# Tile 0's convolution taps and silus move from the preparation to the last feed-forward layer, and the first weights' high parts to VectorE

### What is the reference?

```python
def silu(x): return x * sigmoid(x)

x = hidden                                   # 2048 tokens x 256
xn = layernorm(x)
# the mixer: 4096 inner columns, 64 heads of 64, state 128, chunks of 128
z, xbc, dt = split(xn @ W_in)
xbc = silu(causal_conv4(xbc, conv_w) + conv_b)       # 4 taps per column
xs, B, C = split(xbc)
dt = softplus(dt + dt_bias)
y = ssd(xs, dt, A, B, C) + D * xs
y = rmsnorm(y * silu(z)) * norm_w
mixed = y @ W_out
# the feed-forward net: six layers, hidden width 1024
f = xn
for i in range(6):
    f = gelu(f @ W1[i].T + B1[i]) @ W2[i].T + B2[i] + f
    if i < 5: f = layernorm(f) * LN_G[i] + LN_B[i]
out = x + mixed + f
```

### What does the change do?

- Preparation: x and z of tile 0 are only projected there and copied out raw; z's projections no longer wait for the taps. ScalarE's casts of the second weight (w2) go between the copies of raw x. VectorE makes the high parts of the first weight (w1), before the dt rows; GpSimd's low parts follow that order.
- Last feed-forward layer: in block 1 ScalarE copies raw x to a buffer that the layer norms no longer use and makes the first tap; VectorE makes taps 1 to 3 in six later slots, 1024 columns at a time; behind the last slot ScalarE makes the silus of x and z.
- Start of the mixer: the loads of the units of tile 0 and of tile 2's taps wait for these taps.
- End: the last token copy stands ahead of two others in ScalarE's list, two of the closing row updates stand ahead of the second half of the mean squares, and the result is stored in eight pieces instead of four.

Cut to its core (`tile0` holds the former `xt0` and `zt0`, and the taps; its passing around is left out):

```diff
--- before.py
+++ after.py
@@ -251,7 +255,7 @@
             sp.dma_start(wraw[:], w_xz[0]).then_inc(w_in, 16)
-            sp.dma_start(conv[:], conv_par[0]).then_inc(conv_in, 16)
+            sp.dma_start(tile0.conv, conv_par[0]).then_inc(conv_in, 16)
             sp.dma_start(first.raw[:], w1[0][:, 0:KD * HID]).then_inc(first.loaded, 16)
@@ -283,6 +287,12 @@
             pool.memset(ones[:], 1.0).then_inc(ones_set, 1)
+            for j in range(KH):
+                pool.wait_ge(first.hi_done, j + 1)
+                hj = slice(j * P, (j + 1) * P)
+                pool.tensor_tensor(first.lo[:, :, hj], w1tiles[:, :, hj],
+                                   first.hi[:, :, hj].bitcast(F32),
+                                   ALU.subtract).then_inc(first.split, 1)
@@ -293,20 +303,14 @@
             for j in range(KH):
-                pool.wait_ge(first.hi_done, j + 1)
-                hj = slice(j * P, (j + 1) * P)
-                pool.tensor_tensor(first.lo[:, :, hj], w1tiles[:, :, hj],
-                                   first.hi[:, :, hj].bitcast(F32),
-                                   ALU.subtract).then_inc(first.split, 1)
+                pool.wait_ge(second.hi_done, j + 1)
+                pool.tensor_tensor(second.lo[:, j, :], second.raw[:, j, :], second.hi[:, j, :].bitcast(F32),
+                                   ALU.subtract).then_inc(second.split, 1)
             for b in range(NB):
...
                                    ALU.add).then_inc(tokpar_done, 1)
-            for j in range(KH):
-                pool.wait_ge(second.hi_done, j + 1)
-                pool.tensor_tensor(second.lo[:, j, :], second.raw[:, j, :], second.hi[:, j, :].bitcast(F32),
-                                   ALU.subtract).then_inc(second.split, 1)
@@ -363,8 +367,14 @@
                 project_first(0, b)
+            for b in range(2):
+                pe.wait_ge(x_raw_done, b + 1)
+                project_first(KD, b)
             for s in range(4):
                 g(s)
+            for b in range(2, NB):
+                pe.wait_ge(x_raw_done, b + 1)
+                project_first(KD, b)
             for b in range(NB):
@@ -376,12 +386,8 @@
                 last.then_inc(tr_done, 1)
-            for b in range(NB):
-                if b % 2 == 0:
-                    g(4 + b)
-                    g(5 + b)
-                pe.wait_ge(stages.conv_done, b + 1)
-                project_first(KD, b)
+            for s in range(4, NSEQ):
+                g(s)
@@ -392,6 +398,11 @@
+            def z_raw(k):
+                act.wait_ge(stages.pz_done, k + 1)
+                act.copy(tile0.z[:, k * BLK:(k + 1) * BLK], bank[(6, 7, 0, 1)[k]][:]
+                         ).then_inc(z_raw_done, 1)
@@ -402,7 +413,6 @@
             act.copy(whi[:].rearrange("p k m -> p (k m)"), wraw[:]).then_inc(w_hi_done, 1)
-            act.wait_ge(first.loaded, 32)
             act.wait_ge(consts_in, 48)
@@ -425,17 +435,16 @@
-                    act.wait_ge(conv_in, 16)
+                    act.wait_ge(second.loaded, 16)
                     for k in range(NB):
                         act.wait_ge(stages.px_done, k + 1)
-                        act.activation(xt0[:, k * BLK:(k + 1) * BLK], bank[(6, 7, 0, 1)[k]][:],
-                                       ACT.Identity, bias=conv[:, TAPS:TAPS + 1],
-                                       scale=conv[:, TAPS - 1:TAPS]).then_inc(stages.conv0_done, 1)
+                        act.copy(tile0.x[:, k * BLK:(k + 1) * BLK], bank[(6, 7, 0, 1)[k]][:]
+                                 ).then_inc(x_raw_done, 1)
+                        for j in (2 * k, 2 * k + 1):
+                            act.copy(second.hi[:, j, :], second.raw[:, j, :]).then_inc(second.hi_done, 1)
                 if n == NB + 2:
-                    for j in range(KH):
-                        hj = slice(j * P, (j + 1) * P)
-                        act.copy(first.hi[:, :, hj], w1tiles[:, :, hj]).then_inc(first.hi_done, 1)
+                    for k in range(2):
+                        z_raw(k)
                 act.wait_ge(conv_done, n + 1)
@@ -445,24 +454,14 @@
                                bias=tiny[0:HD, :]).then_inc(logdt_done, 1)
+            for k in range(2, NB):
+                z_raw(k)
             act.wait_ge(xn_out, 16 * NB)
...
                          ).then_inc(tr_copied, 1)
-            for b in range(NB):
-                act.wait_ge(stages.conv_done, b + 1)
-                x = xt0[:, b * BLK:(b + 1) * BLK]
-                act.activation(x, x, ACT.Silu).then_inc(stages.x_done, 1)
-                if b == 1:
-                    act.wait_ge(second.loaded, 16)
-                    for j in range(KH):
-                        act.copy(second.hi[:, j, :], second.raw[:, j, :]).then_inc(second.hi_done, 1)
-            for b in range(NB):
-                act.wait_ge(stages.pz_done, b + 1)
-                act.activation(zt0[:, b * BLK:(b + 1) * BLK], bank[(6, 7, 0, 1)[b]][:],
-                               ACT.Silu).then_inc(stages.z_done, 1)
@@ -512,15 +511,6 @@
-            def first_taps(pair):
...
-                done = [stages.conv0_done, stages.tap1_done, stages.tap2_done, stages.conv_done]
-                for k in range(1, TAPS):
-                    for b in (2 * pair, 2 * pair + 1):
-                        dve.wait_ge(done[k - 1], b + 1)
-                        conv_tap(dve, xt0[:, b * BLK:(b + 1) * BLK], bank[(6, 7, 0, 1)[b]][:],
-                                 conv[:, TAPS - 1 - k:TAPS - k], k).then_inc(done[k], 1)
@@ -537,6 +527,10 @@
             lo_part(NB - 1)
+            dve.wait_ge(first.loaded, 32)
+            for j in range(KH):
+                hj = slice(j * P, (j + 1) * P)
+                dve.tensor_copy(first.hi[:, :, hj], w1tiles[:, :, hj]).then_inc(first.hi_done, 1)
             for b in range(NB):
@@ -556,10 +550,8 @@
             decays(3)
-            first_taps(0)
             masked_g(2)
             masked_g(3)
-            first_taps(1)
             for s in range(4, NSEQ):
@@ -704,11 +696,12 @@
         sp.wait_ge(handover.transposed, KD * NB * (NL - 1))
-        load_units(0)
         feed.rows_out(sp, 0)
         load_w(2)
+        feed.back(sp, 2)
+        sp.wait_ge(conv_done, NB)
+        load_units(0)
         sp.dma_start(conv[:, 0], conv_par[2]).then_inc(conv_in[0], 16)
-        feed.back(sp, 2)
         feed.rows_out(sp, 1)
@@ -742,11 +735,11 @@
         sp.dma_start(fin, tiled(dram.fin)).then_inc(fin_in, 16)
-        for b in range(NB):
-            sp.wait_ge(out_rows, TPB * (b + 1))
-            sp.dma_start(tiled(out)[:, b * TPB:(b + 1) * TPB, :],
-                         acc[:, b * TPB:(b + 1) * TPB, :]).then_inc(out_done, 16)
-        sp.wait_ge(out_done, 16 * NB)
+        for k in range(2 * NB):
+            sp.wait_ge(out_rows, 2 * (k + 1))
+            sp.dma_start(tiled(out)[:, 2 * k:2 * k + 2, :], acc[:, 2 * k:2 * k + 2, :]
+                         ).then_inc(out_done, 16)
+        sp.wait_ge(out_done, 32 * NB)
@@ -1033,12 +1026,15 @@
             silu_x(c, 3)
+            if c == NCT - 1:
+                copy_tokens(c, 3)
             high(c, 0)
...
             high(c, 1)
-            copy_tokens(c, 3)
+            if c < NCT - 1:
+                copy_tokens(c, 3)
             silu_z(c + 1, 1)
@@ -1061,6 +1057,7 @@
             dve.wait_ge(handover.transposed, KD * NB * (NL - 1))
+            dve.wait_ge(conv_done, NB)
             dve.memset(floor[:, 0:1], -CAP).then_inc(floor_set, 1)
@@ -1164,9 +1161,11 @@
             if c + 1 == NCT + 1:
+                finish(0)
+                finish(1)
                 mean_squares(1)
-                for k in range(NB):
-                    finish(k)
+                finish(2)
+                finish(3)
             gate(c + 1, 0)
@@ -1256,6 +1255,8 @@
+        x_raw = u[:].rearrange("p b t d -> p (b t d)")
+        x_raw_copied = sem("x_raw_copied")
         w1tiles = w1raw[:].rearrange("p (k m) -> p k m", k=KD)
@@ -1584,6 +1585,17 @@
+            def tile0_first_tap(k):
+                cols = slice(k * BLK, (k + 1) * BLK)
+                if k == 0:
+                    act.wait_ge(scaled_done, NB * (NL - 1))
+                    act.wait_ge(tr_done, KD * NB * (NL - 1))
+                act.copy(x_raw[:, cols], tile0.x[:, cols]).then_inc(x_raw_copied, 1)
+                act.wait_ge(x_raw_copied, k + 1)
+                act.activation(tile0.x[:, cols], x_raw[:, cols], ACT.Identity,
+                               bias=tile0.conv[:, TAPS:TAPS + 1],
+                               scale=tile0.conv[:, TAPS - 1:TAPS]).then_inc(stages.conv0_done, 1)
@@ -1606,6 +1618,8 @@
                     w2_hi(l + 1, j)
+                if last and b == 1 and j % 2:
+                    tile0_first_tap(j // 2)
                 if j in (3, 6) and before(l, b):
@@ -1618,6 +1632,13 @@
             slots(step)
+            for b in range(NB):
+                cols = slice(b * BLK, (b + 1) * BLK)
```

(28 more changed lines are left out.)

### What did one profiled run look like?

One profiled execution on the slowest core, in us unless ns is written; L12 is line 12 of the kernel. 1 busy time (PEld: TensorE's weight loads), 2 busy tenths in 40 slices (PEclk: granted clock), 3 DMA queues, 4 the chain that ended last, 5 costly groups with the idle time before them and its releaser, 6 DMA issues.

```text
span 1446.7 us, 27134 instructions
## 1 busy us (share of the span) xinstructions
PE 1402.9 (97%) x9432; PEld 1194.0 (83%) x9432; DVE 1171.0 (81%) x2366; ACT 1180.2 (82%) x1973; POOL 1074.8 (74%) x754
## 2 busy tenths in 40 slices
PE   6699999999999999999999999999999999999996
PEld 5589899899898998986888888888888888888885
DVE  7848687787787877368989889898989899898984
ACT  5778879798887888559889888888888888888882
POOL 3547777677677777336888889787888888797886
PEclk9899999999999999999999999999999999999998
DMA  5078466484764754834425344343544444443533
GB/s 200 15 223 290 157 224 194 123 263 129 220 195 141 235 159 150 283 93 139 141 94 144 120 111 145 119 150 98 161 110 130 118 144 122 109 148 115 156 93 126
DMA packets 120952, 220.17 MB, mean 152 GB/s; under 512 B 21040, under 2 KB 41776, under 8 KB 119216
## 3 DMA queue, kind: packets, MB, share of 16 engines
q1 hardware_dynamic: 120816, 218.44, 48.9%
HBM read 157.57 MB, written 60.82 MB: 151 GB/s over the span
## 4 chain that ended last, share of the span: by engine, by line
PE 88%; ACT 4%; DVE 1%; issue 1%; POOL 1%; DVEq 0%; ACTq 0%; POOLq 0%
PE mix_pab L572 24%; PE mlp_p L572 17%; PE mix_py L863 12%; PE mlp_p L1515 6%; PE mlp_p L1517 6%; PE mlp_p L1516 6%; PE mix_pt L841 5%; PE mix_po L883 4%; PE mix_po L884 4%; PE mix_po L885 4%; PE mlp_p L1501 1%; ACT mlp_p L1540 1%; ACT mlp_unit L1585 1%; ACT L1540 0%; ACT mlp_hhi L1544 0%
## 5 line engine op out<-in xcount | busy, mean ns | idle before, releaser
L770 POOL TENSOR_TENSOR mix_dec<-mix_dec,gmat 128x768 f32<-128x768 f32 x192 | 352.9, 1853 | 167.3 <-ACT mix_dec L970 104.8
L1082 DVE SCALAR_TENSOR_TENSOR mix_dec<-mix_srow,tokpar,mix_floor 128x128 f32<-128x128 f32 (+1 forms) x768 | 236.1, 372 | 0.0
L1515 PE MATMUL mlp_p<-w2hi,mlp_hhi 128*128 128x256 f32 x768 | 220.6, 287 | 1.2 <-DVE mlp_u L1646 1.2
L1517 PE MATMUL mlp_p<-w2hi,mlp_hlo 128*128 128x256 f32 x768 | 216.8, 282 | 0.0
L1516 PE MATMUL mlp_p<-w2lo,mlp_hhi 128*128 128x256 f32 x768 | 216.7, 282 | 0.0
L1540 ACT ACTIVATE mlp_p<-mlp_p,mlp_b1c 128x512 f32<-128x512 f32 x192 | 127.5, 664 | 96.3 <-PE mlp_p L572 95.8
L572 PE MATMUL mix_pab<-xhi,mix_whi 128*128 128x512 f32 x496 | 204.2, 412 | 1.3 <-DVE mix_xt L588 1.1
L572 PE MATMUL mix_pab<-xhi,mix_wlo 128*128 128x512 f32 x496 | 196.9, 397 | 0.0
L572 PE MATMUL mix_pab<-xlo,mix_whi 128*128 128x512 f32 x496 | 196.0, 395 | 0.0
L863 PE MATMUL mix_py<-mix_dec,mix_xtok 128*64 128x256 f32 (+1 forms) x2048 | 189.0, 332 | 3.7 <-ACT mix_xtok L1003 2.7
L1634 DVE TENSOR_TENSOR mlp_hlo<-mlp_p,mlp_hhi 128x512 fp32r<-128x512 f32 x192 | 128.7, 682 | 75.2 <-ACT mlp_hhi L1544 75.2
(11 more groups left out here) (149 smaller groups left out, 3764.4 us busy)
## 6 DMA issues: line engine op xcount, KB each, us to landing
mix_srow<-cs_rows SPq DMA_DIRECT2D x192, 256.0 KB, 4.8
dec_units<-mlp_unit SPq DMA_DIRECT2D x64, 384.0 KB, 4.2
mix_dec<-dec_units SPq DMA_DIRECT2D x32, 768.0 KB, 8.3
mlp_srow<-cs_rows SPq DMA_DIRECT2D x64, 256.0 KB, 6.2
mlp_wraw<-w_xz SPq DMA_DIRECT2D x31, 256.0 KB, 3.2
w_split<-mlp_bhi SPq DMA_DIRECT2D x31, 256.0 KB, 2.1
w_split<-mlp_wraw SPq DMA_DIRECT2D x31, 256.0 KB, 2.6
mix_whi<-w_split SPq DMA_DIRECT2D x31, 256.0 KB, 4.7
```

The costliest lines, as they stand in the source:

```text
L770: pool.tensor_tensor(d, d, g, ALU.mult).then_inc(g_done, 1)
L1082: last = dve.scalar_tensor_tensor(ring(c, b)[:, s, h, k], srow[:, b, h, i], tokpar[:, tile, HPT * c + h:HPT * c + h + 1], floor[:, 0:1].br ...
L1515: pe.matmul(dst, hhi[:, j, k], w2hi[:, j, :], start=(j == 0 and t % 2 == 0), stop=False)
L1517: last = pe.matmul(dst, hlo[:, j, k], w2hi[:, j, :], start=False, stop=(j == KH - 1 and t % 2 == 1))
```

### How fast was the old version?

| | before |
|---|---|
| time, median of 3 runs | 1448.52 us (1448.21 to 1450.05) |
| the profiled execution, its own time | 1448.53 us |
| its span | 1446.7 us |
| PE busy | 1402.9 us (97%) |
| VectorE (DVE) / ScalarE (ACT) / GpSimd (POOL) busy | 1171.0 / 1180.2 / 1074.8 us |
| PE busy from 14.0 to 73.2 us (end of the preparation) | 45.18 of 59.20 us |
| PE busy from 73.2 to 600 us (feed-forward layers) | 525.49 of 526.80 us |
| PE busy from 640 to 680 us (start of the mixer) | 35.14 of 40.00 us |
| PE busy from 1390 to 1447 us (end) | 44.74 of 57.00 us |

### What happened to the run time?

Run time stayed within half a per cent, down by 0.44%.

| | before | after |
|---|---|---|
| time, median | 1448.41 us (1447.78 to 1450.05, 5 runs) | 1442.57 us (1440.13 to 1443.56, 5 runs) |
| ratio to before | | 0.9956, 95% interval 0.9943 to 0.9970 |
| the profiled execution, its own time | 1448.53 us | 1442.24 us |
| its span | 1446.7 us | 1440.5 us |
| first matmul of the feed-forward layers, at | 73.27 us | 69.32 us (3.95 earlier) |

The account below looks back on a forecast made before the run. Where the change acts, TensorE was taken to wait for other engines, the preparation ending with a ScalarE chain; TensorE itself is full in the feed-forward layers. 1448.5 - 9.7 + 1 - 2.3 = 1437.5 us, between 1434 and 1441.5.

Parts of the forecast that it names:

- The casts of w1 go to VectorE, idle for 4.88 us; at most 4.0 us, so they fit: Preparation, before 27.56 us: eight half casts, priced from a 512-column pass (1.99 us for four), fit into VectorE's idle time.
- The preparation should end near 63.5 instead of 73.2: Preparation: ScalarE's silus and w2 casts leave the end of its chain, so the preparation ends 9.7 us earlier.
- z's two copies: Preparation, ScalarE: raw z needs two copies there, about 1 us.
- The clock of TensorE: Start of the layers: a colder clock, included in the 1 us lost; 2.5 us in the strongest way to slower.
- The handover: End of the last layer: eight silus and a table load on ScalarE, 6.3 us, mostly absorbed by waits; 1 us lost.
- The end: Kernel's end: earlier token copy, four closing row updates off the final chain, last store half as large; 2.3 us less.

### Why was the prediction wrong: GpSimd's low parts slowed VectorE, which had become the chain?

The time was forecast at 1437.5 us, between 1434 and 1441.5, and came at 1442.57: the right way, half the size. **The main cause: the change put GpSimd's subtractions for the weights' low parts beside VectorE's passes from SBUF to SBUF, and with both at work these passes slowed: the eight casts of w1 took 6.24 us, and 2.94 where the low parts of w1 were moved away.** VectorE's list, with 4.88 us to spare before, became what the preparation waits for. Measured again, the changed kernel had a median of 1440.22 us, inside the stated range, with the same casts (6.26 us): on which side of 1441.5 a median fell was luck, and the step that failed is the same.

- **"The casts of w1 go to VectorE, idle for 4.88 us; at most 4.0 us, so they fit": this step failed.** The price was taken from passes beside which GpSimd was quiet, and without the low parts of w1 beside the casts it holds: with these moved behind GpSimd's softplus the eight casts took 2.94 us and VectorE then idled 2.01 us. But the change moves these low parts too, right behind each cast. So the casts took 6.24 us. The next two groups of passes took 2.51 and 3.59 us instead of 1.99 and 2.49, the second because, late as it now was, its last pass fell beside GpSimd's first softplus pass (1.78 us instead of 0.68). The taps of B and C started at 35.34 instead of 31.87 us (2.84 later from this, and 0.63 from the tokens' later arrival in that execution). With the casts back on ScalarE and the low parts of w1 made last, the taps started at 31.91, the layers at 65.15 us, and the kernel took 1437.72 us: all nine runs of the changed kernel lie between 1440.09 and 1443.56, the four of this one between 1437.47 and 1439.83. With the casts left on VectorE and only the low parts made last it took 1438.39 (1437.24 to 1439.36). So it was not the casts that cost, but what ran beside them.
- **"The preparation should end near 63.5 instead of 73.2": mis-sized for the same reason, once more further on.** The sum removed ScalarE's work behind the dt rows and left these rows where they were, at 59.3 us, but for 1 us for z. The low parts of w2, moved up with their casts, lay beside VectorE's scaling and running sums of dt: 5.33 us instead of 3.52. With these low parts alone moved behind the barrier, the passes took 3.52 again, the layers began at 65.48 us, and the kernel took 1438.49 us. The 2.84 and 1.81 us are together 4.65 us, by which the last taps of C came later. Of that 3.6 us reached the dt rows: in a second profile of the changed kernel ScalarE ends their logarithms at 60.52 us instead of 56.91; the rest was made up because the casts of w1 no longer stand in its list ahead of C's last silus. Then come z's two copies, 1.07 us, as forecast. Those 3.6 us, with 0.6 for later tokens and 1.5 for the clock in the first profile, make 5.7 of the 5.8 us by which the layers began later than forecast: at 69.32 us, a gain of 3.95 us and not 9.7. The forecast 63.5 us was reached in no run; 65.15 is the earliest, and no run moved both groups of low parts away.
- **Which passes slow is plain from the rows.** The last six taps of C, with one input in PSUM, took 4.02 us with GpSimd at rest (low parts of w2 behind the barrier) and 4.02 with its low parts beside them (low parts of w1 behind the softplus). The casts, the other passes from SBUF to SBUF and the running sums slowed. The Trainium skill, GPSIMD Engine Reference, section "8. Key points", says that GpSimd shares its SBUF interfaces with VectorE, with contention for VectorE instructions in a 2-port mode or with two SBUF inputs. The running sums, with two inputs in SBUF, agree: 1.27 us for two with GpSimd at rest, 2.20 beside its low parts. The casts have one input, and no row tells in which mode they ran; 6.24 us against 2.94 would fit a 2-port mode.
- **The clock of TensorE: counted at the wrong place.** A colder clock was allowed for at the start of the layers. There the granted clock was 1.00; it was 0.50, which is the lower level of 1.2 GHz, over the third of z's four projections, behind an idle stretch of 2.06 us in which TensorE waited for VectorE's masks. In a second profile of the same program TensorE had idled 1.84 us, stayed at 1.00, and the layers began at 67.19: 2.13 us earlier. Of that 0.6 us are the tokens; the other 1.5 us arise between the g products and the dt rows' transposes, where z's projections ran at the two clocks. So some 2 us of the miss vary between executions.
- **The handover: right.** Eight silus and a table load were to be absorbed by ScalarE's waits, with 1 us lost. The last work of the layers and the second first-tap of the mixer both came 3.71 us earlier than before, so the handover lost nothing; layers and mixer together gave back 0.52 us where 1 was counted.
- **The end: right, 2.8 us where 2.3 were counted,** by the differences between the profiles 1.16 up to the mean squares (the earlier token copy), 0.90 up to the last row update, and 0.71 behind it, at the last store. No run took these three apart.
- **The sum with measured terms:** 1448.5 - 3.95 + 0.52 - 2.77 = 1442.3 us. TensorE's order is not shown to be a cause: with all projections of z ahead of the g products the layers began at 67.04 us, against 67.19 in the second profile of the changed kernel, and the kernel took 1441.86.

What stays open: with the casts on VectorE and the low parts last, the layers still began 1.2 us later than with the casts on ScalarE; 0.36 us of it is seen on VectorE, and the rest is put down to the lower clock of that execution, though no run held the clock fixed. The times speak for it: the profiled execution, at 1439.36 us, was the slowest of four, and two others took 1437.24 and 1437.57, against 1437.47 to 1437.91 in three of the four with the casts on ScalarE. Open, too, is another order on TensorE: making z's last projections behind the dt rows' transposes, which in the second profile start right behind these projections, at 60.79 us, was not tried.

### What carries over to other kernels?

Idle time of an engine is a place for work only together with what the work sets off: when casts move earlier, the subtractions that wait for them move too, and the price of a pass must be read from a row with the same neighbour at work. Keep GpSimd's SBUF work beside VectorE passes that read PSUM (the six taps took 4.02 us with it and without it), or beside those off the critical chain, or behind a barrier where nothing waits for it: made last or moved behind the barrier, eight subtractions gave back 1.7 to 4.2 us here, by the medians. Before forecasting a chain cut short at its end, check that the list next to it is not then the longest.

### What was not expected of the hardware?

- VectorE's casts of 128x256 fp32 from SBUF took 0.28 us each with GpSimd at rest and 0.82 to 0.85 beside its subtractions of the same size: three times as long. The mean of eight hides this (0.37 and 0.78 us), since in both cases the first cast took 1.53 us beside one longer subtraction of 1.29 us. GpSimd slowed as well: its softplus passes took 1.62 us beside VectorE's SBUF passes, 1.26 to 1.30 otherwise.
- One program took 1440.1 to 1440.2 us in four of its runs and 1442.2 to 1443.6 in five. Its two profiles differ by a granted clock of 0.50 or 1.00 over z's third projection, and by 0.6 us in the tokens' arrival. The Trainium skill, TensorE: Matmul & The Clock Gate, section "What's actually happening", says that the count of slow matmuls at the start of a kernel varies from run to run of the same kernel. Within a kernel these two profiles show the same, with 3 us at 0.50 in one and none there in the other.
